# An expert layer with four chunks in flight instead of two, the choice of experts as a step of its own

**Profiler page.** The page is one execution under the profiler, slowest core; times in us unless marked ns, Lnnn a source line. Parts: engine busy times, 40 slices in busy tenths (PEclk is TensorE's granted clock), DMA queues, the critical chain, the costliest instruction groups (busy, mean ns, idle before and its releaser), DMA issues. The chain is left out here.

```text
span 4671.3 us, 73374 instructions
## 1 busy us (share of the span) xinstructions
PE 3574.1 (77%) x23500; PEld 1740.1 (37%) x23500; DVE 3593.3 (77%) x5130; ACT 2209.1 (47%) x3908; POOL 2443.5 (52%) x1940
## 2 busy tenths in 40 slices
PE   6949999999994888888666777777777777775565
PEld 3614444444442555555422222222222222221355
DVE  5767777777744888888639999989999899999444
ACT  3606666666672222222146566656565556654111
POOL 1120000000002777777448888888888888889212
PEclk8959999999996998998887888878888888886777
DMA  5864454555512111111012222222222222221211
GB/s 161 276 103 61 67 74 69 76 72 71 74 29 67 32 36 40 35 38 35 26 48 56 62 58 56 61 57 51 52 57 61 62 61 62 61 51 41 62 58 52
DMA packets 272872, 300.53 MB, mean 64 GB/s; under 512 B 34431, under 2 KB 203510, under 8 KB 272470
## 3 DMA queue, kind: packets, MB, share of 16 engines
q1 hardware_dynamic: 272478, 295.68, 28.5%
HBM read 210.22 MB, written 84.51 MB: 63 GB/s over the span
## 5 line engine op out<-in xcount | busy, mean ns | idle before, releaser
L1645 POOL TENSOR_TENSOR d_dBu<-d_dtu,d_Bn 128x1024 f32<-128x1024 f32 x512 | 1202.5, 2375 | 181.5 <-DVE d_h L1712 181.4
L749 DVE TENSOR_REDUCE b_Gc<-b_pS 128x1 f32<-128x512 f32 (+4 forms) x1248 | 748.1, 644 | 297.8 <-PE b_pS L630 189.8
L1493 ACT ACTIVATE d_dA<-d_dt,d_decay 128x512 f32<-128x512 f32 x1024 | 689.8, 687 | 443.8 <-DVE d_h L1712 429.7
L712 ACT ACTIVATE b_P<-b_pT 128x512 f32<-128x512 f32 (+1 forms) x1120 | 583.4, 575 | 397.3 <-PE b_pT L618 233.5
L1712 DVE TENSOR_TENSOR_SCAN d_h<-d_dA,d_dBu 128x512 f32<-128x512 f32 x512 | 585.8, 1202 | 95.4 <-ACT d_dA L1493 81.0
L1712 DVE TENSOR_TENSOR_SCAN d_h<-d_dA,d_last_h,d_dBu 128x512 f32<-128x512 f32 x512 | 616.0, 1261 | 51.7 <-ACT d_dA L1493 50.1
L584 POOL CAST b_gp<-b_gT 32x128 bf16<-32x128 f32 x32 | 8.9, 280 | 1032.4 <-ACT b_gT L696 1032.4
L628 PE MATMUL b_pS<-b_KS,b_QS 99*128 99x512 bf16 (+3 forms) x1536 | 473.4, 338 | 89.7 <-DMA b_V<-scratch_v 64.5
L616 PE MATMUL b_pT<-b_QS,b_KS 102*128 102x512 bf16 (+3 forms) x1536 | 470.9, 330 | 37.2 <-issue 20.8
L1719 DVE TENSOR_TENSOR d_h<-d_h,d_C 128x2048 f32<-128x2048 f32 x192 | 433.7, 2259 | 0.5 <-PE d_C L1376 0.5
L1448 PE MATMUL d_f<-d_xnT,w_inT 128*128 128x512 f32 x512 | 329.0, 777 | 127.3 <-DVE d_h1e L1779 61.6
(11 more groups left out here) (294 smaller groups left out, 6288.1 us busy)
## 6 DMA issues: line engine op xcount, KB each, us to landing
d_Bn<-scratch_bs SPq DMA_DIRECT2D x64, 1024.0 KB, 8.3
scratch_parts<-a_part SPq DMA_DIRECT2D x48, 512.0 KB, 4.0
b_QS<-scratch_parts SPq DMA_DIRECT2D x192, 128.0 KB, 6.8
b_KS<-scratch_parts SPq DMA_DIRECT2D x192, 128.0 KB, 7.2
scratch_v<-a_v SPq DMA_DIRECT2D x16, 1024.0 KB, 7.4
b_V<-scratch_v SPq DMA_DIRECT2D x32, 512.0 KB, 11.0
a_x<-in_L_attn_x_dram SPq DMA_DIRECT2D x16, 512.0 KB, 7.5
scratch_o<-b_O SPq DMA_DIRECT2D x16, 512.0 KB, 10.7
```

Of the source, the lines that this page charges most:

```text
L712: act.activation(t[:, heads[0]:heads[-1] + 1, c * CH:c * CH + w], pT[:, place % RING, 0:len(heads) * w].rearrange("p (h w) -> p h w", w=w) ...
L749: dve.tensor_reduce(Gc[:, m.k % 2, c, :].rearrange("p (h t) -> p h t", t=QT)[:, heads[0]:heads[-1] + 1, qt], pS[:, j % RING, 0:len(heads) ...
L1493: act.activation(dA[:, m % 2, :], dt[:, c.k % 2, m, :], ACT.Exp, scale=decay[:, m, n:n + 1]).then_inc(dA_d, 1)
L1645: pool.tensor_tensor(dBu[:, n % 2, 2 * j:2 * j + 2, :], dtu[:, c.k % 2, 2 * j:2 * j + 2, :], Bn[:, n // BG % 2, n % BG, :].unsqueeze(1).to ...
```

**Starting point.**

| what | value |
|---|---|
| time, median of 3 runs | 4681.29 us |
| the profiled execution: its own time | 4673.13 us |
| its span in the trace | 4671.3 us |
| mean granted TensorE clock over the span | 0.858 |
| TensorE matmul busy, whole span | 3574.1 us, 77% |
| VectorE busy, whole span | 3593.3 us, 77% |
| ScalarE / GpSimd busy, whole span | 2209.1 us / 2443.5 us |
| output multiplications `og` of the 16 chunks start | 4393.2 to 4663.0 us |

**Computes.**

```python
h = _layernorm(x, axis=-1) * (1 + cb) + sb            # per row, cb and sb per batch element
x = x + gb * _L1_ffn_ref(h, ...)

def _L1_ffn_ref(x, base_W, base_b, shared_A, shared_B, routed_A, routed_B, router_W, router_b):
    E, R, K = (6, 16, 2)
    base_out = jnp.einsum('bsi,oi->bso', x, base_W) + base_b
    shared_out = jnp.einsum('bsr,or->bso', jnp.einsum('bsi,ri->bsr', x, shared_A), shared_B)
    gate = jax.nn.softmax(jnp.einsum('bsi,ei->bse', x, router_W) + router_b, axis=-1)
    topk_w, topk_i = jax.lax.top_k(gate, K)
    sparse_w = jnp.sum(jax.nn.one_hot(topk_i, E) * topk_w[..., None], axis=-2)
    sparse_w = sparse_w / (jnp.sum(sparse_w, axis=-1, keepdims=True) + 1e-06)
    h = jnp.einsum('bsi,eri->bser', x, routed_A)
    routed_outs = jnp.einsum('bser,eor->bseo', h, routed_B)
    return base_out + shared_out + jnp.einsum('bseo,bse->bso', routed_outs, sparse_w)
```

**Modification.** In one step of the pipeline every engine now works on up to four chunks: f (load, statistics, normalizing), g = f - 1 (turning, modulation, the small multiplication into `p_a`), d = f - 2 (choice of experts) and c = f - 3 (turning of `hw`, output, store). `x` has 8 buffers instead of 4, `hT` and `gate` 4 instead of 2, `p_a` 2 instead of 1. All 19 steps are written out, with constant addresses and counts. On VectorE the small operations of the choice stand between statistics and modulation, and each waits for its forerunner just ahead of its own issue. On TensorE the turning of `hw` comes first in the step, then that of `xn`, the output and `p_a`.

```diff
-        total, U = B * T // CH, 2 * T // CH
+        total = B * T // CH
+        XS, HS_, GS = 8, 4, 4
-        p_tr, p_a, p_hw, p_o = ps("tr", [P, KD, CH]), ps("a", [P, CT, P]), ps("hwp", [P, CH]), ps("o", [P, CT, D])
+        p_tr, p_a, p_hw, p_o = ps("tr", [P, KD, CH]), ps("a", [P, 2, CT, P]), ps("hwp", [P, CH]), ps("o", [P, CT, D])
-        def chunks(eng, step):
-            pipeline(eng, lambda at, front, s: step(at if front else None, at.back(1) if s >= 1 else None), total, U, U + 1, 1)
+        LAG_G, LAG_D, LAG_C = 1, 2, 3
+        def chunks(step):
+            for s in range(total + LAG_C):
+                step(*(s - lag if 0 <= s - lag < total else None for lag in (0, LAG_G, LAG_D, LAG_C)))
 # tensor, in this order in a step
+                if c is not None:
+                    wait(pe, hw_d, 2 * c + 2)
+                    wait(pe, hwT_d, c)
+                    ... # transposes hw of c into p_hw, then_inc(hw_tr)
+                if g_ is not None:
+                    wait(pe, xn_d, g_ + 1)
+                    wait(pe, hT_d, g_)
+                    ... # transposes xn of g_ into p_tr, then_inc(tr_d)
                 if c is not None:
-                    wait(pe, hwT_d, c.times(1, 1))
+                    wait(pe, hwT_d, c + 1)
+                    wait(pe, og_d, c)
                     ... # output of c into p_o, then_inc(o_mm)
-                if a is not None:
-                    wait(pe, hT_d, a.times(1, 1))
-                    wait(pe, hw_d, a.times(2, 0))
+                if g_ is not None:
+                    wait(pe, hT_d, g_ + 1)
+                    wait(pe, hw_d, 2 * g_ - 2)
                     ... # hT of g_ into p_a[:, g_ % 2], then_inc(a_mm)
 # scalar: before exp of c, xn of a, hwT of c; after
+                if d is not None:
+                    wait(act, soft, NSOFT * (d + 1))
+                    act.activation(ex[:, d % 2, :, :], lg[:, :, :], ACT.Exp).then_inc(ex_d, 1)
+                if c is not None:
+                    wait(act, hw_tr, c + 1)
+                    wait(act, o_mm, c - 1)
+                    act.activation(hwT[:, c % 2, :], p_hw[0:NHW, :], ACT.Copy).then_inc(hwT_d, 1)
+                if f is not None:
+                    ... # xn of f, as before
 # vector: before stats(a), lg/mx/lg(c), sm ... w, hw(c), hT(a), og(c); after
+                stats(f), tiles 0 and 1        # wait x_in
+                lg(d); hw[0:RK](d); mx(d)      # wait a_mm d + 1
+                stats(f), tiles 2 and 3
+                lg - mx (d)
+                aggregate(f)
+                sm, 1/sm, g (d)                # wait ex_d d + 1
+                hT(g_), half 0                 # wait tr_d g_ + 1
+                top, pair (d)
+                hT(g_), half 1
+                rep, w, wsum, + 1e-6, 1/wsum, w, hw (d)
+                og(c)                          # wait o_mm c + 1
```

More of the change, by code:

```diff
@@ L1810, in experts @@
         B = A["L0_attn_x"].shape[0]
-        total, U = B * T // CH, 2 * T // CH
+        total = B * T // CH
+        XS, HS_, GS = 8, 4, 4
         out = S["out"]
-        gate = sb("gate", [P, 2, D])
-        x, xn, hT = sb("x", [P, 4, CT, D]), sb("xn", [P, 2, CT, D]), sb("hT", [P, 2, KD, CH])
+        gate = sb("gate", [P, GS, D])
+        x, xn, hT = sb("x", [P, XS, CT, D]), sb("xn", [P, 2, CT, D]), sb("hT", [P, HS_, KD, CH])
         st, mv, rstd, nmr, half = sb("st", [P, 2, CT, 6]), sb("mv", [P, 2, CT, 2]), sb("rstd", [P, 2, CT]), sb("nmr", [P, 2, CT]), sb("half", [P, CT])
@@ L1817, in experts @@
         rb = sb("rb", [P, NE])
-        lg, mx, ex, sm, g = sb("lg", [P, CT, NE]), sb("mx", [P, CT]), sb("ex", [P, 2, CT, NE]), sb("sm", [P, CT]), sb("g", [P, 2, CT, 2 * NE])
+        lg, mx, ex, sm, g = sb("lg", [P, CT, NE]), sb("mx", [P, CT]), sb("ex", [P, 2, CT, NE]), sb("sm", [P, CT]), sb("g", [P, CT, 2 * NE])
         top, pair, rep, wsum, w = sb("top", [P, CT, 8]), sb("pair", [P, CT, 8]), sb("rep", [P, CT, 2 * NE]), sb("wsum", [P, CT]), sb("w", [P, CT, NE])
         hw, hwT, og = sb("hw", [P, 2, CT, NHW]), sb("hwT", [NHW, 2, CH]), sb("og", [P, 2, CT, D])
-        p_tr, p_a, p_hw, p_o = ps("tr", [P, KD, CH]), ps("a", [P, CT, P]), ps("hwp", [P, CH]), ps("o", [P, CT, D])
-        rb_in, const, x_in, g_in = sem("rb_in"), sem("const"), [sem(f"x_in{i}") for i in range(4)], [sem("g_in0"), sem("g_in1")]
+        p_tr, p_a, p_hw, p_o = ps("tr", [P, KD, CH]), ps("a", [P, 2, CT, P]), ps("hwp", [P, CH]), ps("o", [P, CT, D])
+        rb_in, const, x_in, g_in = sem("rb_in"), sem("const"), [sem(f"x_in{i}") for i in range(XS)], [sem(f"g_in{i}") for i in range(GS)]
         stat, rs_step, rs, xn_d, tr_d, hT_d, a_mm = (sem(n) for n in ("stat", "rs_step", "rs", "xn", "tr", "hT", "a_mm"))
         soft, ex_d, soft2, hw_d, hw_tr, hwT_d, o_mm, og_d, out_d = (sem(n) for n in ("soft", "ex", "soft2", "hw", "hw_tr", "hwT", "o_mm", "og", "out"))
-        stored, passed = [sem(f"stored{i}") for i in range(4)], sem("passed")
+        stored = [sem(f"stored{i}") for i in range(XS)]
         block = local.enter_context(nc.Block())
         NSOFT, NPICK = 3, 11
-        def chunks(eng, step):
-            pipeline(eng, lambda at, front, s: step(at if front else None, at.back(1) if s >= 1 else None), total, U, U + 1, 1)
+        LAG_G, LAG_D, LAG_C = 1, 2, 3
+        def chunks(step):
+            for s in range(total + LAG_C):
+                step(*(s - lag if 0 <= s - lag < total else None for lag in (0, LAG_G, LAG_D, LAG_C)))
         def tiles(t, n):
@@ L1840, in load @@
             def load(n):
[L1841 to L1851, removed]
-                if c is not None:
-                    wait(sp, out_d, c.times(1, 1))
-                    sp.dma_start(out[bass.ds(c.times(CH), CH), :].rearrange("(t p) d -> p t d", p=P), x[:, c.k % 4, :, :]).then_inc(stored[c.k % 4], 16)
@@ L1855, in _ @@
-            chunks(sp, step)
-            for i in range(4):
-                sp.wait_ge(stored[i], 16 * total // 4)
+                wait(sp, stored[n % XS], n // XS * 16)
+                sp.dma_start(x[:, n % XS, :, :], S["x3"][n * CH:(n + 1) * CH, :].rearrange("(t p) d -> p t d", p=P)).then_inc(x_in[n % XS], 16)
+                if n % 2 == 0:
+                    wait(sp, og_d, n - 2 * (GS - 1))
+                    sp.dma_start(gate[:, n // 2 % GS, :], S["mod"][n // 2:n // 2 + 1, 1, GB, :].to_broadcast([P, D])).then_inc(g_in[n // 2 % GS], 16)
@@ new lines, in step @@
+            def step(f, g_, d, c):
+                if f == 0:
+                    load(0)
+                    load(1)
+                if f is not None and f + 2 < total:
+                    load(f + 2)
+                if c is not None:
+                    wait(sp, out_d, c + 1)
+                    sp.dma_start(out[c * CH:(c + 1) * CH, :].rearrange("(t p) d -> p t d", p=P), x[:, c % XS, :, :]).then_inc(stored[c % XS], 16)
+            chunks(step)
+            for i in range(XS):
+                sp.wait_ge(stored[i], 16 * total // XS)
@@ L1859, in _, with step @@
         @block.tensor
         def _(pe):
-            def step(a, c):
-                if a is not None:
-                    wait(pe, xn_d, a.times(1, 1))
-                    wait(pe, hT_d, a.times(1, 0))
+            def step(f, g_, d, c):
+                if c is not None:
+                    wait(pe, hw_d, 2 * c + 2)
+                    wait(pe, hwT_d, c)
+                    for t in range(CT):
+                        last = pe.transpose(p_hw[0:NHW, t * P:(t + 1) * P], hw[:, c % 2, t, :], K["ident"][:, :])
+                    last.then_inc(hw_tr, 1)
+                if g_ is not None:
+                    wait(pe, xn_d, g_ + 1)
+                    wait(pe, hT_d, g_)
@@ L1865, in step @@
                     for k in range(KD):
                         for t in range(CT):
-                            last = pe.transpose(p_tr[:, k, t * P:(t + 1) * P], xn[:, a.k % 2, t, k * P:(k + 1) * P], K["ident"][:, :])
+                            last = pe.transpose(p_tr[:, k, t * P:(t + 1) * P], xn[:, g_ % 2, t, k * P:(k + 1) * P], K["ident"][:, :])
                     last.then_inc(tr_d, 1)
                 if c is not None:
-                    sl = c.k % 2
-                    wait(pe, og_d, c.times(1, 0))
@@ L1872, in step @@
[L1872 to L1876, removed]
-                    wait(pe, hwT_d, c.times(1, 1))
+                    wait(pe, hwT_d, c + 1)
+                    wait(pe, og_d, c)
                     for t in range(CT):
                         for k in range(KD):
-                            pe.matmul(p_o[:, t, :], hT[:, sl, k, t * P:(t + 1) * P], K["baseT"][:, k, :], start=(k == 0), stop=False)
-                        last = pe.matmul(p_o[:, t, :], hwT[:, sl, t * P:(t + 1) * P], K["bcatT"][0:NHW, :], start=False, stop=True)
+                            pe.matmul(p_o[:, t, :], hT[:, c % HS_, k, t * P:(t + 1) * P], K["baseT"][:, k, :], start=(k == 0), stop=False)
```

(159 more changed lines are left out.)

**Forecast.** A ring, not a full engine, was taken to bound the expert stage: 15 x (18.0 - 11.1) = 103 us gained, less 8 us filling and 3 us irregular steps. Net 92 us gives 4589 us, range 4568 to 4624.

**After the run.** The kernel now needs 2.6% less time.

The kernel after takes 4559.45 us, the median of 4 runs (4555.56 to 4562.61), against 4680.49 us (4 runs) for the kernel before: a ratio of 0.9739 with a 95% interval of 0.9722 to 0.9755, 121.0 us less. The profiled execution took 4555.56 us, its span is 4553.8 us, 117.5 us shorter than the span before. Over the whole span TensorE's matmuls are busy 3530.3 us (78%), 43.8 us less, VectorE 3596.2 us (79%), as much as before, and the mean granted clock is 0.868 instead of 0.858.

The account below looks back on a forecast made before the run.

Parts of the forecast that it names:

- the choice alone: Expert stage: the choice runs on another chunk than the output, so VectorE and TensorE overlap; 103 us gained over 15 steps.
- a shorter ring: Expert stage after the change: logits, exponential, copy, output, small multiplication, next logits; 10.2 us at full clock.
- the small multiplication into `p_a` and the next logits: The end of the predicted expert-stage ring: small multiplication on TensorE, 1.94 us, then the next chunk's logits.
- for which I had put 3 us: First part of the predicted ring: logits, exponential and copy of `hwT`, about 3 us.
- the output and the small multiplication, 7.2 us: TensorE's part of the predicted ring at full clock: four output tiles 5.2 us, small multiplication 1.94 us.
- a mean clock near 0.9: TensorE in the expert stage: most of the fall to half clock disappears, from mean 0.78; ring 11.1 us.
- the missing 29 us: Whole kernel: the gap between the forecast of 4589 us and the measured 4559.45 us.
- Filling: Start of the expert stage: filling four levels instead of two puts the first output some 8 us later.
- The 3 us for irregular steps: Expert stage: a few irregular steps may cost another 3 us.
- my lower end of 4568 us: Whole kernel: the fast end of the predicted range, 4568 to 4624 us.
- The case of full clock: Expert stage at full clock all along: the kernel takes about 4575 us.
- a TensorE that stays at 1.2 GHz: Expert stage: ring 17.4 us, 9 us gained, 11 lost filling, about 4695 us; chance of slower by over 0.2%: 0.02.

**Why the prediction fell short of the gain.**

**The main cause.** The kernel became 121 us faster because the chains of work that lead to the output of a chunk no longer run in the step of that output. The choice of experts is one of them, and that it must leave is shown: with the choice put back into the step of the output (the order on TensorE and ScalarE moved with it, buffers, interleaving and written-out steps kept) the kernel took 4696.16 us, 0.29% more than the kernel before, with a step of 18.65 us. With the choice in its own step a step is 9.83 us on the mean (18.0 before), and the 15 distances between the gate multiplications `og` of the 16 chunks account for 122.3 us.

**The other chain.** The prediction spoke of the choice alone, but the 5.80 us for which TensorE idled before ended with `xn`, the normalized rows, and not with the choice. In the step read from the kernel before, the choice was ready 0.2 us before TensorE began to turn its result (4508.30 against 4508.51 us), and in the same kernel with its steps written out 1.7 us before, since TensorE was still turning `xn`. The change parts normalizing and turning too, so it removes both chains. That the choice has to move is measured; that moving it alone would be enough is not, as no run keeps normalizing and turning in one step and moves only the choice.

**How it divides.** TensorE stood still 5.8 us in a step before and then worked for some microseconds at 1.2 GHz; the mean granted clock was 0.76. Ten useless multiplications per chunk in that idle time, in the otherwise old and written-out kernel, raised it to 1.00 and saved 40.7 us. So about a third of the gain can be had by the clock with the old order; the other two thirds, 121.0 - 40.7 = 80 us, are by difference what VectorE and TensorE gain by working at the same time. Two stretches of the trace before, behind that idle time (stretch, length, busy us of PE, PEld, DVE, ACT, POOL, granted clock, DMA share, GB/s):

```profile
4507.00:4509.00 2.00, 2.00 (x11) 1.97 (x11) 1.03 (x4) 0.00 (x0) 0.00 (x0) 0.50 0.38 125
...
4513.00:4515.00 2.00, 2.00 (x6) 1.64 (x5) 0.00 (x0) 0.00 (x0) 0.00 (x0) 0.50 0.00 0
```

The Trainium skill, "TensorE: Matmul & The Clock Gate", section "HAM oscillation — how this bites in real kernels", describes such a cycle of bursts and idle gaps in which each burst starts throttled; the trace before agrees, with 5.80 us of idle time and a clock of 0.50 behind it. In the trace after, with 1.50 us of idle time in a step, no burst starts throttled: the clock is 1.00.

**The ring, its length.** I said that a shorter ring remains, because ScalarE issues its exponential ahead of the copy of `hwT` (the turned `hw` that the output needs), and put it at 10.2 us at full clock. The steady step is 10.04 us, and with ScalarE's copy put ahead of its exponential it fell to 8.67 us. So the order on ScalarE was in the ring, as I said. That 10.2 and 10.04 us lie so close is luck, as the next paragraph shows.

**The ring, its way.** I let it close through the small multiplication into `p_a` and the next logits. That was wrong. In a steady step of the trace after, the small multiplication ends at 4458.20 + 1.94 = 4460.14 us and the logits are read at 4460.26 us, but the subtraction behind them ends only at 4462.16 us, with the end of GpSimd's addition for the chunk in output. Gate multiplication, addition, subtraction, exponential, copy, output: 1.30 + 2.35 + 0.05 us until 4462.16, and 0.79 until the output starts, 5.55 until the next gate multiplication, together 10.04 us. With the logits in PSUM the subtraction took 175 ns on the mean and the step 9.26 us. In that run the logits start at 4462.92 us and the output at 4464.82 us, 1.9 us later, for which I had put 3 us; the output and the small multiplication, 7.2 us, were sized right (4462.95 to 4468.25 + 1.94 in the kernel after). The 1.1 us too many stood by chance in the place of the 0.8 us of the addition that I had left out. The trace before already had the sign: the same subtraction took 0.28 us there and ended at 4502.95 us, 0.04 us behind the addition (4500.57 + 2.34). The Trainium skill, "SBUF — State Buffer", section "Who interferes with whom", states that a VectorE instruction with two SBUF inputs contends with a GpSimd instruction that reads SBUF, and that the one which issues second blocks until the first ends; here the subtraction ends 0.05 us behind the addition, and with one of its inputs in PSUM it does not wait.

**The step that failed: the clock.** I expected the new step to keep a part of the fall to half clock, took a mean clock near 0.9, and so 11.1 us where my ring at full clock gives 10.2. The step turned out to hold 1.50 us of idle time, and in the trace after the clock is 1.00 from 4400 to 4540 us. That is 0.9 us a step, 13.5 of the missing 29 us. A small slip is in it: 3 + 7.2 / 0.9 is 11.0 and not 11.1 us.

**The smaller terms, all missed to the same side.** Filling was put at 8 us, and measured about 2 (first gate multiplication 33.6 us behind the stage's first VectorE instruction, 31.7 us before): 6 us. The 3 us for irregular steps did not occur: the gate multiplications are 10.03 to 10.06 us apart up to the last but one. The last step, without a new chunk behind it, is shorter, 4545.7 - 4538.8 = 6.9 us, which gives 3 us. The ring of 10.04 instead of 10.2 us gives 2 us. Together 28 of 29 us; my lower end of 4568 us stood 9 us above the time. The case of full clock was in the text with 4575 us, and was too slow by these smaller terms.

**What moved nothing.** Writing out the steps of the old kernel gave a ratio of 1.0001 (0.999 to 1.0011). The chance of a slower kernel through a TensorE that stays at 1.2 GHz did not come true anywhere in the steady stage.

**What to carry to other kernels.**

When two engines each idle half of a step, look for the long chains that stand between two uses of an engine, and give them steps of their own; here buffers and interleaving without that gave nothing that could be measured. Look at every chain that ends in the step: the wait that the trace names (`xn` here) need not be the one you have in mind, and a chain with 1.7 us of slack takes over as soon as the first is gone. Price the clock with it: look how long the idle gap of the new step will be, and compare it with gaps and the clock behind them in the same trace, instead of taking a mean over old steps. What is left afterwards can be a ring again, and a row that takes five times what it takes elsewhere (0.94 us against 0.17 for 128x24) can point at a neighbour: look which engine's instruction ends at the same moment.

**What the runs showed that I had not expected.**

- Useless matmuls made a kernel 0.86% faster (4642.93 against 4683.67 us) by raising the granted clock from 0.75 to 1.00.
- A subtraction of 128x24 elements, 0.17 us of work, took 0.94 us beside GpSimd's addition of two SBUF operands, while the statistics ahead of it, with one SBUF input, took their usual 0.74 us for two. Moving the logits to PSUM removed it.
- Exchanging two instructions on ScalarE, which is busy 25% of the stage (35.46 of 140 us), shortened the step from 10.04 to 8.67 us.
